# Token shift of the feed forward part: SBUF transfers in place of shift-matrix matmuls

**Profile.** How to read it: one execution, slowest core, us unless ns; L and a number is a source line. 1 busy time by engine, 2 the same in 40 slices (tenths; PEclk the granted TensorE clock), 3 DMA queues, 4 the chain that set the end, 5 groups by cost and what they waited for, 6 DMA issues and landing times. The chain is left out here.

```text
span 5524.1 us, 209963 instructions
## 1 busy us (share of the span) xinstructions
PE 5015.2 (91%) x86704; PEld 4191.8 (76%) x86704; DVE 3987.9 (72%) x7728; ACT 3054.5 (55%) x5635; POOL 3425.4 (62%) x2161
## 2 busy tenths in 40 slices
PE   5999999994999999999999999999999998588879
PEld 3888888883788888888888888888888887355557
DVE  3666666665888888888888888888888886554443
ACT  1333333332666666666666666666666665366654
POOL 1111111114899999998999999989999996221212
PEclk9999999997999999999999999999999999798888
DMA  1000000002222232223222322232222221000000
GB/s 42 6 6 4 5 6 6 5 5 63 74 62 62 65 81 62 62 65 80 63 62 63 81 62 62 63 80 63 63 63 71 62 63 46 4 0 0 0 5 16
DMA packets 365274, 241.47 MB, mean 44 GB/s; under 512 B 147278, under 2 KB 360924, under 8 KB 364012
## 3 DMA queue, kind: packets, MB, share of 16 engines
q1 hardware_dynamic: 362428, 232.91, 17.2%
q10 hardware_dynamic: 2480, 3.02, 0.2%
HBM read 24.58 MB, written 4.21 MB: 5 GB/s over the span
## 5 line engine op out<-in xcount | busy, mean ns | idle before, releaser
L1191 POOL TENSOR_TENSOR b_rnorm<-b_ss,neghalf 128x16 f32<-128x16 f32 x384 | 1118.5, 2913 | 76.0 <-DVE b_ss L1685 64.9
L1187 POOL TENSOR_TENSOR b_rot<-b_t 128x1024 f32<-128x1024 f32 x384 | 907.7, 2364 | 141.7 <-DVE b_t L1674 135.9
L1672 DVE TENSOR_TENSOR b_t<-psum,b_cosg 128x1024 f32<-128x1024 f32 x384 | 470.3, 1225 | 452.9 <-ACT b_sq L1552 449.7
L1196 POOL TENSOR_TENSOR b_qk<-b_rot,b_rnorm 128x1024 f32<-128x1024 f32 x384 | 731.8, 1906 | 57.9 <-POOL b_rnorm L1191 6.4
L1552 ACT ACTIVATE b_sq<-psum 128x1024 f32<-128x1024 f32 x384 | 394.0, 1026 | 510.0 <-PE psum L1307 509.9
L365 POOL TENSOR_TENSOR a_k_diag<-a_k_parts,a_head_rows 128x1024 fp32r<-128x1024 f32 x64 | 119.9, 1896 | 738.3 <-PE psum L502 668.8
L1302 PE MATMUL psum<-b_w_hi,b_xT_parts 128*128 128x512 f32 x1152 | 523.9, 455 | 30.6 <-issue 23.3
L1679 DVE TENSOR_REDUCE b_ss<-b_sq 128x16 f32<-128x1024 f32 x384 | 464.3, 1209 | 0.0
L1307 PE MATMUL psum<-b_w_hi,b_xT_parts 128*128 128x512 f32 x1152 | 458.8, 398 | 2.1 <-issue 2.1
L1303 PE MATMUL psum<-b_w_lo,b_xT_parts 128*128 128x512 f32 x1152 | 456.6, 396 | 3.0 <-issue 3.0
L1386 PE MATMUL psum<-b_wo,b_oT 128*128 128x128 f32 x3072 | 426.2, 282 | 0.8 <-ACT b_oT L1570 0.8
(11 more groups left out here) (248 smaller groups left out, 12371.8 us busy)
## 6 DMA issues: line engine op xcount, KB each, us to landing
b_v_win<-b_v SPq DMA_DIRECT2D x2304, 65.0 KB, 2.0
b_v_win<-b_v SPq DMA_DIRECT2D x1152, 32.5 KB, 1.8
oa<-XR SPq DMA_DIRECT2D x1024, 2.0 KB
xcur<-X SPq DMA_DIRECT2D x112, 128.0 KB, 2.0
b_wqkv<-in_L_ffn_Wqkv_dram SPq DMA_DIRECT2D x6, 1536.0 KB, 6.7
b_wo<-in_L_ffn_Wo_dram SPq DMA_DIRECT2D x12, 256.0 KB, 2.8
out_dram<-X SPq DMA_DIRECT2D x8, 256.0 KB, 2.3
b_w<-in_L_ffn_W_dram SPq DMA_DIRECT2D x6, 341.0 KB
```

Source lines behind the costliest of these rows:

```text
L1187: nc.gpsimd.tensor_tensor(rot[:, i, :, :], t1[:, i, :, :], t2[:, i, :, :], ALU.add).then_inc(rot_done, 1)
L1191: nc.gpsimd.tensor_tensor(rnorm[:, i, :], ss[:, i, :], neghalf[:, :], ALU.pow).then_inc(rn_done, 1)
L1196: nc.gpsimd.tensor_tensor(qk[:, i, :, :], rot[:, i, :, :], rnorm[:, i, :, None].broadcast_to((P, 16, BD)), ALU.mult).then_inc(qk_done, 1)
L1672: nc.vector.tensor_tensor(t14, x4, tab(cosg, slice(0, BD), BD), ALU.mult)
```

**Starting point.**

- time, median of 3 runs: 5525.84 us (5525.65 to 5528.64)
- the profiled execution: its time, its span: 5526.1 us, 5524.1 us
- TensorE busy (PE, over the span): 5015.2 us, 91%
- GpSimd (POOL), VectorE (DVE), ScalarE (ACT) busy: 62%, 72%, 55%
- mean share of the DMA engines, slices of the local stage: 2 to 3 tenths
- `xcur<-X`: issues, size, time from issue to landing: x112, 128.0 KB, 2.0 us

**Task.**

```python
def shift_tokens(t):
    a, s = jnp.split(t, 2, -1)
    s = jnp.pad(s, ((0, 0), (1, 0), (0, 0)))[:, :-1]
    return jnp.concatenate([a, s], -1)
...
def ffn_layer(x, g, bln, W1, b1, W2, b2):
    mu = x.mean(-1, keepdims=True)
    var = ((x - mu) ** 2).mean(-1, keepdims=True)
    xn = (x - mu) / jnp.sqrt(var + 1e-05) * g + bln
    hg = xn @ W1 + b1
    a, gate = jnp.split(hg, 2, -1)
    return a * jax.nn.gelu(gate, approximate=False) @ W2 + b2
...
for i in range(DEPTH):      # DEPTH = 6
    x = attn_layer(shift_tokens(x), Wqkv[i], q_scale[i], k_scale[i], Wo[i]) + x
    x = ffn_layer(shift_tokens(x), ln_g[i], ln_b[i], W1[i], b1[i], W2[i], b2[i]) + x
```

**Change tried.** The two shift matrices and the three matmuls of `shift_x` on TensorE are gone. SyncE's queue now writes a tile `x_shifted` with three transfers a pass, after the token fetch and ahead of the window copies: the lower half of the channels as it is, the upper half one partition on, and the one row that crosses from the first tile into the second. The row ahead of the first token is set to zero once. VectorE's statistics and ScalarE's scaling read `x_shifted` in SBUF instead of the PSUM bank, and TensorE's wait for the residual of the feed forward part before (`x_ffn`), which guards that bank, moves to the transpose in slot 1. In `layer_norm` four semaphores are merged, with the same instructions and waits.

```diff
@@ layer_norm
-                            dve.wait_ge(stats_ok, (n + 1) * GT)
+                            dve.wait_ge(moments, n * STEPS + GT + 1)
...
@@ setup
+                    nc.vector.memset(x_shifted[0:1, 0, D // 2:D], 0.0)
@@ SyncE
+                    def shift_x(f, b):
+                        sp.wait_ge(x_added, f * SEQ + SEQ)
+                        half, at = D // 2, b * LT
+                        sp.dma_start(x_shifted[:, :, 0:half], X[:, bass.ds(at, LT), 0:half]).then_inc(shifted, 16)
+                        sp.dma_start(x_shifted[1:P, :, half:D], X[0:P - 1, bass.ds(at, LT), half:D]).then_inc(shifted, 16)
+                        sp.dma_start(x_shifted[0:1, 1, half:D], X[P - 1:P, bass.ds(at, 1), half:D]
+                                     .rearrange("p a c -> p (a c)")).then_inc(shifted, 16)
...
                         n = l * B + b
                         if x_follows:
                             fetch_x(l, b + 2)
+                        if ffn:
+                            shift_x(n - 1, before(b))
@@ TensorE
-                    def shift_x(f, b):
-                        pe.wait_ge(x_added, f * SEQ + SEQ)
+                    def turn_xn(f):
                         pe.wait_ge(x_ffn, f + B)
-                        r3, half = ffn_rows, D // 2
-                        nc.tensor.matmul(r3[:, :, half:D], shift_in[:, :], X[:, bass.ds(b * LT, LT), half:D],
-                                         start=True, stop=False, skip_group_check=True)
-                        nc.tensor.matmul(r3[:, 1:2, half:D], shift_over[:, :], X[:, bass.ds(b * LT, 1), half:D],
-                                         start=False, stop=False, skip_group_check=True)
-                        nc.tensor.matmul(r3[:, :, 0:half], ident[:, :], X[:, bass.ds(b * LT, LT), 0:half],
-                                         start=False, stop=True, skip_group_check=True).then_inc(shifted, 1)
-
-                    def turn_xn(f):
                         pe.wait_ge(xn_done, LT * (f + 1))
...
-                            if j == 0 and ffn:
-                                shift_x(f, before(b))
@@ ScalarE
-                            nc.scalar.activation(xn[:, t, :], ffn_rows[:, t, :], ACT.Identity, bias=shift[:, t:t + 1],
+                            nc.scalar.activation(xn[:, t, :], x_shifted[:, t, :], ACT.Identity, bias=shift[:, t:t + 1],
@@ VectorE
-                        dve.wait_ge(shifted, f + 1)
+                        dve.wait_ge(shifted, (f + 1) * 48)
...
-                            nc.vector.bn_stats(st6[:, t, :], ffn_rows[:, t, :]).then_inc(st_done, 1)
+                            nc.vector.bn_stats(st6[:, t, :], x_shifted[:, t, :]).then_inc(st_done, 1)
```

More of the change, by code:

```diff
@@ L96, in shape_constants @@
     c["rot_sin"] = lay(sin * scale * f(8), sin * inv)
[L97 to L101, removed]
     e = np.zeros((NEXP, NPR, 2, EH), f)
@@ L853, in _, with layer_norm @@
                     sp.wait_ge(oa_st, 16 * B * 4 * 16)
-        def layer_norm(tag, residual=None, load=None, keep=None, store=None):
+        def layer_norm(tag, residual, load=None, keep=None, store=None):
             GT = 8
@@ L862, in layer_norm @@
                 rstd = sb(st, f"{tag}_rstd", [P, 2, GT])
-                stats_ok, mv_ok, var_ok, rstd_ok, normed = (
-                    sem(f"{tag}_{n}") for n in ("stats_ok", "mv_ok", "var_ok", "rstd_ok", "normed"))
-                added = sem(f"{tag}_added") if residual is not None else None
+                moments, var_ok, rstd_ok, normed = (
+                    sem(f"{tag}_{n}") for n in ("moments", "var_ok", "rstd_ok", "normed"))
+                STEPS = 2 * GT + 1
                 kept = sem(f"{tag}_kept") if keep is not None else None
@@ L887, in statistics @@
                             tiles = bass.ds(n * GT, GT)
[L888 to L892, removed]
+                            nc.vector.tensor_tensor(X[:, tiles, :], X[:, tiles, :], residual[:, tiles, :],
+                                                    ALU.add).then_inc(moments, 1)
+                            dve.wait_ge(moments, n * STEPS + 1)
+                            nc.vector.memset(pause[:, :], 0.0)
                             for j in range(GT):
                                 nc.vector.bn_stats(stats[:, u, j, :], X[:, bass.ds(n * GT + j, 1), :]
-                                                   .rearrange("p a c -> p (a c)")).then_inc(stats_ok, 1)
-                            dve.wait_ge(stats_ok, (n + 1) * GT)
+                                                   .rearrange("p a c -> p (a c)")).then_inc(moments, 1)
+                            dve.wait_ge(moments, n * STEPS + GT + 1)
                             nc.vector.memset(pause[:, :], 0.0)
                             for j in range(GT):
-                                nc.vector.bn_aggr(mv[:, u, j, :], stats[:, u, j, :]).then_inc(mv_ok, 1)
-                            dve.wait_ge(mv_ok, (n + 1) * GT)
+                                nc.vector.bn_aggr(mv[:, u, j, :], stats[:, u, j, :]).then_inc(moments, 1)
+                            dve.wait_ge(moments, (n + 1) * STEPS)
                             nc.vector.tensor_scalar(var[:, u, :], mv[:, u, :, 1], EPS, None, ALU.add).then_inc(var_ok, 1)
@@ L951, in build_program @@
             lng, lnb = sb(st, "b_lng", [P, 1]), sb(st, "b_lnb", [P, 1])
-            shift_in, shift_over = sb(st, "b_shift_in", [P, P]), sb(st, "b_shift_over", [P, P])
+            x_shifted = sb(st, "b_x_shifted", [P, LT, D])
             masks0 = sb(st, "b_masks0", [P, LT, 2 * WIN])
@@ L1033, in _ @@
                         sp.dma_start(t[:, :, :, :].rearrange("p t a d -> p (t a d)"), T[name]).then_inc(c_ld, 16)
-                    sp.dma_start(shift_in[:, :], T["shift_in"]).then_inc(c_ld, 16)
-                    sp.dma_start(shift_over[:, :], T["shift_over"]).then_inc(c_ld, 16)
                     sp.dma_start(masks0[:, 0, :], T["window_first"]).then_inc(c_ld, 16)
                     sp.dma_start(masks0[:, 1, :], T["window"]).then_inc(c_ld, 16)
-                    sp.wait_ge(c_ld, 96)
+                    sp.wait_ge(c_ld, 64)
                 @block.gpsimd
@@ L1053, in _ @@
                     nc.vector.memset(xT_parts[64:128, :, 0:1].bitcast(F32), 0.0)
-                    dve.wait_ge(c_ld, 96)
+                    nc.vector.memset(x_shifted[0:1, 0, D // 2:D], 0.0)
+                    dve.wait_ge(c_ld, 64)
                     nc.vector.tensor_copy(masks_bf[:, :, :], masks0[:, :, :])
@@ L1113, in windows, with before, one_pass @@
                                              v[WIN * (c - 1):WIN * (c + 1), s, j, :, :]).then_inc(win_ld[s], 16)
-                    def one_pass(l, b, x_follows=True, next_wo=False, rest=False, next_ffn=False):
+                    def shift_x(f, b):
[5 more added lines that the diff above has]
+                                     .rearrange("p a c -> p (a c)")).then_inc(shifted, 16)
+                    def before(b):
+                        return (b - 1) % B if isinstance(b, int) else b - 1
+                    def one_pass(l, b, x_follows=True, next_wo=False, rest=False, next_ffn=False, ffn=True):
                         n = l * B + b
@@ L1156, in _ @@
                         windows(0, s)
-                    one_pass(0, 0)
+                    one_pass(0, 0, ffn=False)
                     one_pass(0, 1)
@@ L1174, in _ @@
                         windows_loaded(sp, s, DEPTH * B)
+                    shift_x(DEPTH * B - 2, B - 2)
+                    shift_x(DEPTH * B - 1, B - 1)
                 @block.gpsimd
@@ L1491, in one_pass @@
                                 outputs(j + 1)
-                            if j == 0 and ffn:
-                                shift_x(f, before(b))
                             if j == 1 and ffn:
                                 turn_xn(f)
-                    def before(b):
-                        return (b - 1) % B if isinstance(b, int) else b - 1
                     one_pass("first", 0, 0, ffn=False, output=False, new_layer=0)
@@ L1518, in _ @@
                     ffn_output(f - 1)
-                    shift_x(f, B - 1)
                     turn_xn(f)
```

**Forecast.** The prediction took TensorE's instruction stream to bound each pass; removing 1.05 us in each of 96 passes, counted as about 95 us in all, with transfers hidden except 1 or 2 us at the end, gave 5435 us, between 5418 and 5478.

**Effect.** Run time stayed within half a per cent, down by 0.27%.

| | before | changed kernel |
|---|---|---|
| time, median of 6 runs | 5527.24 us | 5512.06 us (5505.93 to 5522.48) |
| ratio to before, 95% interval | | 0.9973, 0.996 to 0.9986 |
| profiled execution: time, span | 5526.1, 5524.1 us | 5516.7, 5514.7 us |
| start of statistics to the next, 60 passes in the middle of the layers | 2056.6 us | 2005.3 us |
| the same, the 35 others | 1226.2 us | 1254.5 us |

The kernel is faster by 15 us, 0.27%. The two rows on passes are worked out from the starts of the statistics in the traces: passes in the middle of a layer became 0.86 us shorter each (51.3 us in all), the passes about the layer changes 28 us longer together. That makes 23 us less from the first statistics to the last; the two profiled executions differ by 9.

A forecast was written before the change was run, and what follows sets the result against it.

The forecast's parts named there:

- TensorE's own instructions set the pass: Local-attention stage, 96 passes: TensorE, busy 387 of 400 us at full clock, sets the length of a pass.
- a shift held it for 1.05 us: Slot 0 of every pass: projection starts 1.84 us after the value products with the shift, 0.79 without; difference on TensorE.
- The sum over all 96 passes, about 95 us: Whole stage: 1.05 us over 96 passes is 101 us, counted as about 95 because first and last passes wait elsewhere.
- next limit: Engines behind TensorE in the stage: GpSimd nearest, busy 359 of 400 us, 10% to spare; VectorE busy 329.
- the rows land 4.2 us after the fetch is issued: SyncE's queue, each pass: fetch issued at 2618.98, three more issues of 0.55 us, 2.0 us to landing, about 2623.2.
- stay hidden: Statistics of each pass: rows land about 2623.2, wanted near 2624.0, so VectorE should not wait for the transfers.
- one normal pass stands for all 96: Whole stage: times read from one pass's timeline were applied to the 96 passes, sequences of six layers.
- a margin of one or two microseconds: Transfers ahead of the statistics in each pass: the slack claimed to keep them hidden, only one or two microseconds.
- the delayed window copies cost nothing: SyncE's queue, each pass: window copies delayed by 1.7 us but needed most of a pass later.
- The way to the other side: Each pass: rows 5 us late, VectorE holds GpSimd and TensorE, about 2 us net, 5700 us; chance of slower 0.06.

**Why the prediction was right in direction and wrong in size.**

The main cause: the shifted rows, which TensorE used to write and three transfers on SyncE's queue now bring, reach VectorE about 12 us late in one pass at each of four layer changes, and 5 us late at two more places. With the transfers left out the kernel takes 5447.2 us, with them 5512.1: they cost 65 of the 80 us that the matmuls were worth.

- That TensorE's own instructions set the pass in the middle of a layer, and that a shift held it for 1.05 us: right. The start of the projection moved from 1.84 to 0.79 us after the value products, and with the transfers left out 60 middle passes went from 2056.6 to 1999.4 us, 0.95 us each. The sum over all 96 passes, about 95 us, was too high: the matmuls were worth 80. About 6 us of the 1.05 us a pass went missing in the middle passes, 12 us in the 35 others, which became only 0.69 us shorter each. A likely part is VectorE, which the sum had left out as a next limit: TensorE's weight loads for the query and key transposes waited for VectorE's normalised outputs 7.0 us in 11 waits before, and 34.8 us in 85 waits with the transfers left out (31.7 in the changed kernel). No run isolates it. Before, then with the transfers left out:

```profile
PEld psum L1291 <- DVE b_o L1711: 7.0, 11, 1.1
```

```profile
PEld psum L1300 <- DVE b_o L1703: 34.8, 85, 1.0
```

- That the rows land 4.2 us after the fetch is issued (the fetch and three more issues at 0.55 us each, then 2.0 us) and stay hidden: this step failed. They land 7.2 us after it, in a normal pass 0.1 to 0.2 us after VectorE is ready. The 2.0 us were those of another transfer, the token fetch, whose 128 rows of 1 KB start within 0.5 us; the transfer of 127 rows starts its 254 pieces over 3.7 us and holds the issue of whatever stands behind it for 2 us. With the 127 rows cut into 112 and 15 the kernel took 5491.5 us. The Trainium skill states a rule for this in "DMA: Bandwidth & Descriptors", section "Why a DMA increments its semaphore by 16 and not by 1": a transfer issued by SyncE uses the largest number of DMA engines up to 16 that divides the outer counts of both its sides, so that 127 partitions go through a single one and 112 or 128 through 16. The trace agrees: 254 pieces in 3.7 us against 224 in 0.45.
- That one normal pass stands for all 96, so that a margin of one or two microseconds would hold everywhere: this is the larger miss. At a layer change SyncE comes to the shift transfers 8.7 us later against VectorE's need than in a normal pass. Its window copies end 4.7 us later against that need; the rest is the issuing of the weight loads, 1.9 us, and the jump back in its loop over the layers, which takes 2.5 us where it took 0.24 before. Behind the load of the projection weights the issue of the third transfer is then held for 5.6 us and the rows land 3.1 us slower. With the same transfers issued ahead of the last window copies of the pass before, the kernel took 5476.2 us: 36 us back, and VectorE's waits for the rows fell from 97.7 to 6.4 us.
- That the delayed window copies cost nothing: right for the load as such. The kernel before with the same three transfers added and VectorE waiting for them only a pass or more later took 5523.7 us, ratio 0.9996. With VectorE waiting for them ahead of the statistics, and the matmuls still in place, it took 5553.7 us: the wait is what costs.
- The way to the other side was named (rows 5 us late, VectorE holding everything) but put into each pass, at 5700 us, or nowhere. It happened in six passes, 12 us deep in four and 5 us in two; the other waits for the rows were at most 3.5 us. That is the case between the two that the range of 5418 to 5478 us did not hold.
- Not foreseen: the stall pulls TensorE's clock down. Over the stage it ran at 1.2 GHz for 71.7 us, before for 17.1, and with the transfers left out for 20.5. Half of the difference to before, 27 us, is an estimate from these numbers of the most that this cost; no run isolates it.

Open: how the 29 us between the kernel with earlier transfers and the one without any divide. Part of it is GpSimd's wait for the token fetch, 23 us in five waits beyond the first. Open too is what the slower jump costs alone: at most the 2.3 us more at each of four layer changes, some 9 us, an estimate from the trace.

**What to carry to other kernels.**

When work moves from an engine to a transfer, look at the issuing queue in the busiest pass (a layer change, a weight load) and not in a typical one: the engine that consumes in order turns one late landing into a stall of the whole pipeline. Issue such a transfer as soon as its input exists, ahead of copies that have slack. Price a transfer by one with the same count of rows, and cut odd counts such as 127 into a multiple of 16 and a small rest. Look for gaps at the loop jumps of the issuing engine too: with the transfers added to the loop, a jump that took 0.25 us took 2.5.

**What the runs showed of the hardware.**

- A transfer of 127 partitions x 2 pieces of 256 bytes started its pieces over 3.7 us, one of 128 x 2 within 0.38 us, one of 112 x 2 within 0.45 us.
- The transfer issued behind the one of 127 rows took about 2.6 us to issue instead of 0.6, whatever its form (16 pieces of 16 bytes, 2 of 256) and whichever it was (the single row or a window copy); right after a load of 1536 KB it took 3.7 to 5.8 us.
- SyncE's jump back in its loop over the layers took 2.5 to 2.8 us at four layer changes in the changed kernel and 0.24 to 0.25 us in the kernel before.
- After TensorE had run dry at the layer change, its clock stood at 0.50 of full for 10 us (2559 to 2569 us), in which it was busy for 5.33 us after 9.11 us idle. In the same 10 us the kernel before had full clock and 9.70 us busy.
